# Attention with the exponentials as the stationary operand of the value product, queries in two halves, three score buffers

### What is the reference?

```python
def _L0_attn_ref(hidden_states, wq_a, q_a_norm_w, wq_b, wkv_a, kv_a_norm_w, wkv_b, wo):
    ...  # NH = 16 heads; q_nope, q_pe, compressed_kv, k_pe are 64 wide, SEQ = 2048, HID = 2048
    q = rms_norm(hidden_states @ wq_a, q_a_norm_w) @ wq_b
    ckv = hidden_states @ wkv_a
    kv = rms_norm(compressed_kv, kv_a_norm_w) @ wkv_b
    q_pe = apply_rope(q_pe, cos, sin)
    k_pe = apply_rope(k_pe, cos, sin)
    query_states = jnp.concatenate([q_nope, q_pe], axis=-1)
    key_states = jnp.concatenate([k_nope, k_pe], axis=-1)
    attn = jnp.einsum('bhqd,bhkd->bhqk', query_states, key_states) * SOFTMAX_SCALE
    attn = jax.nn.softmax(attn.astype(jnp.float32), axis=-1).astype(query_states.dtype)
    out = jnp.einsum('bhqk,bhkd->bhqd', attn, value_states)
    out = out.transpose(0, 2, 1, 3).reshape(b, s, NH * V_DIM)
    return out @ wo

x = x + _layernorm(_L0_attn_ref(_layernorm(x), ...))
x = x + _layernorm(_L0_ffn_ref(_layernorm(x), ...))
```

### What was edited?

A unit is now half of the queries (512) of one head against one key tile; the halves are the outer order, the heads the inner, so that all heads of the first half come before the second. An exponential still covers 1024 columns, but these are two successive key tiles of one half and head. There are three score buffers. In the value product, `eS` is loaded as weights in blocks of 128 queries, and the 65 value columns stream through; the sums come with the queries on partitions and the denominator in a column of its own. VectorE multiplies them by the inverse into `Ob`, and a DMA transposes `Ob` for each pair of heads into `woL`. The flip and the spreading on TensorE, `O_s` and `den_b` go. The queries of the unit after the next are made in the sums' buffer that is free. The projection of tile 0 no longer splits off the last pair of heads, and one exponential comes ahead of the last latents.

```diff
+NU = 2 * NH * RT_F
+W = 2
+NG = -(-NU // W)
 NE = 6
 LAG = 3
+NS = 3
+NOB = 4
...
-        psS = [PS2.enter_context(nc.psum_tensor(f"psS{i}", [128, 1024], F32)) for i in range(2)]
-        psO = [PS2.enter_context(nc.psum_tensor(f"psO{i}", [128, 512], F32)) for i in range(3)]
-        psPr = PS2.enter_context(nc.psum_tensor("psPr", [128, 512], F32))
+        psS = [PS2.enter_context(nc.psum_tensor(f"psS{i}", [128, W * 512], F32)) for i in range(NS)]
+        psO = [PS2.enter_context(nc.psum_tensor(f"psO{i}", [128, 512], F32)) for i in range(2)]
...
+            for pi in range(NH):
+                c, p = divmod(pi, NH // 2)
+                sp.wait_ge(v_ob, 2 * pi + 2)
+                sp.dma_start_transpose(
+                    out=woL[p][:, c * 512:(c + 1) * 512].rearrange("p (t r) -> p t r", r=128),
+                    in_=Ob[pi % NOB][:, :]).then_inc(d_ob[pi % NOB], 16)
...
+            def query_a(i):
+                c, h = divmod(i, NH)
+                mm = te.matmul(psO[(i + 1) % 2][:, :], wqbaug_b[:, h * 192:h * 192 + 128],
                                rqT[:, c * 512:(c + 1) * 512], start=True, stop=True)
+                if i >= 3:
+                    mm._wait_ge(v_ob, i - 2)
                 mm.then_inc(t_Qa, 1)
...
-            def den_flip(h):
...
-            def rec_spread(h, half):
...
+            def scores(e):
+                for j, u in enumerate(range(e * W, min((e + 1) * W, NU))):
+                    i, kt = divmod(u, RT_F)
+                    if kt == 0:
+                        te.wait_ge(v_qx, i + 1)
+                    mm = te.matmul(psS[e % NS][:, j * 512:(j + 1) * 512],
+                                   cT[:, kt * 128:(kt + 1) * 128], QX[i % 3][:, :],
+                                   start=True, stop=True)
+
+                    if j == 0 and e >= NS:
+                        mm._wait_ge(a_exp, e - NS + 1)
                 mm.then_inc(t_S, 1)
...
+            def attend(e):
+                for j, u in enumerate(range(e * W, min((e + 1) * W, NU))):
+                    i, kt = divmod(u, RT_F)
+                    h = i % NH
+                    if kt == 0:
+                        if i == 0:
+                            te.wait_ge(v_VL, 2 * GR)
+                        elif i + 1 < 2 * NH:
+                            te.wait_ge(v_qx, i + 2)
+                        else:
+                            te.wait_ge(v_ob, i - 1)
+                    for t in range(4):
+                        mm = te.matmul(psO[i % 2][:, t * 65:(t + 1) * 65],
+                                       eS[e % NE][:, j * 512 + t * 128:j * 512 + (t + 1) * 128],
+                                       Vsb[kt][:, h * 65:(h + 1) * 65], start=(kt == 0 and t == 0),
+                                       stop=(kt == RT_F - 1), skip_group_check=True)
                     if kt == RT_F - 1:
                         mm.then_inc(t_O, 1)
+                    if kt == 4 and i + 2 < 2 * NH:
+                        query_a(i + 2)
+                    if kt == 9 and i + 2 < 2 * NH:
+                        query_b(i + 2)
...
+            values(RT_F - GR)
+            done = 0
+            for e in range(1, NG):
+                scores(e)
+                if e < GR:
+                    values(RT_F - GR + e)
+                else:
+
+                    for g in range(done, min(done + 2, e - LAG + 1)):
+                        attend(g)
+                        done = g + 1
+            for g in range(done, NG):
+                te.wait_ge(a_exp, g + 1)
                 attend(g)
...
-            te.wait_ge(v_wol, 2 * (NH - 2))
-            project_part(0, psW, 0, range(7))
-            project_part(0, psW, 1, range(7))
-            den_flip(NH - 1)
-            project_part(0, psW, 2, range(7))
-            rec_spread(NH - 1, 0)
-            project_part(0, psW, 3, range(7))
-            rec_spread(NH - 1, 1)
-
-            te.wait_ge(v_wol, 2 * NH - 1)
-            for c in range(4):
-                project_part(0, psW, c, [7]).then_inc(t_W, 1)
-            te.wait_ge(v_wol, 2 * NH)
+            for i in range(NOB):
+                te.wait_ge(d_ob[i], 16 * (NH // 2 // NOB))
+            project_out(0, psW)
+            te.wait_ge(v_ob, 2 * NH)
             project_out(1, psF)
...
+            def exponential(e):
+
+                n = min(W, NU - e * W) * 512
+                ac.activation(eS[e % NE][:, 0:n], psS[e % NS][:, 0:n], AF.Exp,
+                              scale=SCALE).then_inc(a_exp, 1)._wait_ge(t_S, e + 1)
+
+            exponential(0)
             inv_rms(RT_F // GR - 1)
...
+            for e in range(1, NG):
+                exponential(e)
...
+            def heads_out(i):
+                pi, ph = divmod(i, 2)
+                ps3 = psO[i % 2][:, 0:260].rearrange("p (t k) -> p t k", k=65)
                 ve.wait_ge(t_O, i + 1)
...
+                n = vs.after(ve.reciprocal(rec[ph][:, :].rearrange("p (t k) -> p t k", k=1),
+                                           ps3[:, :, 64:65]))
+
+                if ph == 0 and pi >= NOB:
+                    ve.wait_ge(d_ob[pi % NOB], 16 * (pi // NOB))
+                ve.wait_ge(vs.sem, n)
+                ve.tensor_tensor(
+                    Ob[pi % NOB][:, :].rearrange("p (t k) -> p t k", k=128)[:, :, ph * 64:(ph + 1) * 64],
+                    ps3[:, :, 0:64], bass.AP(rec[ph], 0, [[4, 128], [1, 4], [0, 64]]),
+                    ALU.mult).then_inc(v_ob, 1)
...
+            for i in range(2 * NH):
+                if i >= 1:
+                    heads_out(i - 1)
+                if i + 2 < 2 * NH:
+                    query(i + 2, psO[(i + 1) % 2], psO[(i + 1) % 2])
+            heads_out(2 * NH - 1)
```

More of the change, by code:

```diff
@@ L150, in build_full @@
         ones_b = always.take("ones_b", [128, 128])
-        ones_f = always.take("ones_f", [128, 1])
         brow_b = always.take("brow_b", [128, D])
@@ L172, in build_full @@
         amem = Stretch(nc, kmem.at, SB_HI)
[L173 to L177, removed]
+        QX = [amem.take(f"QX{i}", [128, 512]) for i in range(3)]
+        eS = [amem.take(f"eS{i}", [128, W * 512]) for i in range(NE)]
+        Ob = [amem.take(f"Ob{i}", [128, 512]) for i in range(NOB)]
+        rec = [amem.take(f"rec{i}", [128, 4], F32) for i in range(2)]
         u_s = amem.take("u_s", [64, 512], F32)
@@ L261, in build_full @@
         d_last = sem("d_last")
+        d_ob = [sem(f"d_ob{i}") for i in range(NOB)]
         p_eps, p_V1, p_blk = sem("p_eps"), sem("p_V1"), sem("p_blk")
@@ L270, in build_full @@
         p_row = sem("p_row")
-        t_wqk, v_wqk, p_one, v_den = sem("t_wqk"), sem("v_wqk"), sem("p_one"), sem("v_den")
-        v_den0 = sem("v_den0")
+        t_wqk, v_wqk, p_one = sem("t_wqk"), sem("v_wqk"), sem("p_one")
         t_S, t_O, t_Qa, t_Qb = sem("t_S"), sem("t_O"), sem("t_Qa"), sem("t_Qb")
-        t_den, t_BC, a_exp = sem("t_den"), sem("t_BC"), sem("a_exp")
-        v_qa, v_qx, v_oev, v_rec, v_wol = sem("v_qa"), sem("v_qx"), sem("v_oev"), sem("v_rec"), sem("v_wol")
+        a_exp = sem("a_exp")
+        v_qa, v_qx, v_ob = sem("v_qa"), sem("v_qx"), sem("v_ob")
         t_W, v_mvb, a_rb, v_x1 = sem("t_W"), sem("v_mvb"), sem("a_rb"), sem("v_x1")
@@ L308, in _sync @@
                     load(rt + NXT)
[L311 to L315, removed]
+            for pi in range(NH):
[4 more added lines that the diff above has]
+                    in_=Ob[pi % NOB][:, :]).then_inc(d_ob[pi % NOB], 16)
+                if pi == NH - 2:
+                    sp.wait_ge(v_qx, 2 * NH)
+                    for q in range(2):
+                        sp.dma_start(out=xr[q][:, :],
+                                     in_=x_full[q * 128:(q + 1) * 128, :]).then_inc(d_xr[q], 16)
+            sp.wait_ge(t_S, NG)
+            sp.wait_ge(t_O, 2 * NH)
+            for q in range(2, NX):
                 sp.dma_start(out=xr[q][:, :],
@@ L369, in _pool @@
             pl.wait_ge(p_blk, 3)
-            pl.memset(ones_f[:, :], 1.0).then_inc(p_one, 1)
+            pl.memset(rqT[64:128, :], 0.0).then_inc(p_one, 1)
             pl.wait_ge(p_one, 1)
-            pl.memset(rqT[64:128, :], 0.0).then_inc(p_one, 1)
+            pl.memset(wqbaug_b[64:128, :], 0.0).then_inc(p_one, 1)
             pl.wait_ge(p_one, 2)
-            pl.memset(wqbaug_b[64:128, :], 0.0).then_inc(p_one, 1)
+            pl.memset(wqbaug_b[0:64, NH * 192:], 0.0).then_inc(p_one, 1)
             pl.wait_ge(p_one, 3)
-            pl.memset(wqbaug_b[0:64, NH * 192:], 0.0).then_inc(p_one, 1)
-            pl.wait_ge(p_one, 4)
             for rt in range(RT_F):
@@ L470, in _tensor @@
             te.wait_ge(v_wqk, 1)
-            te.wait_ge(p_one, 4)
+            te.wait_ge(p_one, 3)
             te.wait_ge(v_ct, RT_O // GR)
-            for c in range(2):
-                te.matmul(psP[c][:, 0:512], wqbaug_b[:, 0:128], rqT[:, c * 512:(c + 1) * 512],
+            for h in range(2):
+                te.matmul(psP[h][:, 0:512], wqbaug_b[:, h * 192:h * 192 + 128], rqT[:, 0:512],
```

(148 more changed lines are left out.)

### What did one profiled run look like?

One profiled execution on the slowest core, in us unless ns is written; L12 is line 12 of the kernel. 1 busy time (PEld: TensorE's weight loads), 2 busy tenths in 40 slices (PEclk: granted clock), 3 DMA queues, 4 the chain that ended last, 5 costly groups with the idle time before them and its releaser, 6 DMA issues.

```text
span 642.9 us, 7476 instructions; the slowest of 8 cores (634.8 to 642.9 us)
## 1 busy us (share of the span) xinstructions
PE 506.4 (79%) x2496; PEld 223.2 (35%) x2496; DVE 364.5 (57%) x656; ACT 341.0 (53%) x426; POOL 24.6 (4%) x59
## 2 busy tenths in 40 slices
PE   0000644638899999999999999984999999999974
PEld 0000211213244444444444444442444444444431
DVE  1612444444466666666666666358386686686633
ACT  0512183741699999999999999901021021022011
POOL 8000000000600000000000000000000000000000
PEclk9999958577799999999999999996999999999978
DMA  7999877721899993000000001251132432312311
GB/s 180 257 188 241 255 189 203 131 46 20 130 164 172 170 165 55 1 1 1 1 1 0 2 2 39 93 197 33 34 132 54 143 132 49 83 66 44 88 66 65
DMA packets 64534, 62.55 MB, mean 97 GB/s; under 512 B 54448, under 2 KB 56496, under 8 KB 60528
## 3 DMA queue, kind: packets, MB, share of 16 engines
q1 hardware_dynamic: 55264, 46.15, 27.0%
q0 software_dynamic: 9232, 15.93, 16.8%
HBM read 57.03 MB, written 8.39 MB: 102 GB/s over the span
## 4 chain that ended last, share of the span: by engine, by line
PE 74%; DVE 7%; SPq 6%; DMA 4%; issue 4%; ACT 4%; DVEq 0%; ACTq 0%
PE psS L531 18%; PE psF L612 17%; PE psO L544 17%; PE psW L589 7%; SPq L303 5%; PE psA L413 3%; DMA slab<-lnb 2%; PE psB L413 2%; DMA xtmp<-x_full 2%; DVE st L823 2%; PE psPr L486 1%; PE psX L441 1%; ACT lnb L691 1%; PE psPr L500 1%; PE psPr L521 1%
## 5 line engine op out<-in xcount | busy, mean ns | idle before, releaser
L750 ACT ACTIVATE eS<-psS 128x1024 bf16<-128x1024 f32 x256 | 245.1, 1027 | 11.9 <-PE psS L531 9.6
L531 PE MATMUL psS<-QX,cT 128*128 128x512 bf16 x512 | 154.0, 383 | 2.8 <-DVE cT L859 2.8
L544 PE MATMUL psO<-eS,V 128*65 128x512 bf16 x512 | 152.6, 380 | 0.6 <-ACT eS L750 0.6
L612 PE MATMUL psF<-Wt,lnT 128*128 128x512 bf16 x512 | 119.4, 389 | 3.8 <-DVE xr L1066 3.8
L544 PEld LDWEIGHTS psO<-eS,V 128*65 128x65 bf16 x512 | 57.1, 112 | 60.3 <-DVE O_s L905 3.9
L413 PE MATMUL psA<-slab,wqkva_b 128*128 128x512 bf16 x64 | 22.5, 529 | 66.0 <-DMA slab<-lnb 65.8
L612 PEld LDWEIGHTS psF<-Wt,lnT 128*128 128x128 bf16 x512 | 50.8, 100 | 66.2 <-issue 9.8
L531 PEld LDWEIGHTS psS<-QX,cT 128*128 128x128 bf16 x512 | 42.1, 98 | 52.1 <-ACT eS L750 27.1
L589 PE MATMUL psW<-wo_b,woL 128*128 128x512 bf16 x224 | 50.0, 379 | 3.4 <-ACT a_sb L775 3.4
L1049 DVE BATCH_NORM_STATS2 st6f<-psF 128x6 f32<-128x512 f32 x32 | 21.5, 692 | 50.3 <-PE psF L625 50.3
L823 DVE BATCH_NORM_STATS2 st<-xtmp 128x6 f32<-128x512 f32 x64 | 39.5, 679 | 17.6 <-DMA xtmp<-x_full 17.2
(11 more groups left out here) (117 smaller groups left out, 453.7 us busy)
## 6 DMA issues: line engine op xcount, KB each, us to landing
xtmp<-x_full SPq DMA_DIRECT2D x16, 1024.0 KB, 7.6
Wt<-wt POOLq DMA_DIRECT2D x16, 512.0 KB, 52.3
xr<-x_full SPq DMA_DIRECT2D x8, 1024.0 KB, 6.7
out<-xr SPq DMA_DIRECT2D x7, 1024.0 KB, 3.9
wo_b<-wo POOLq DMA_DIRECT2D x1, 4096.0 KB, 30.9
wqkva_b<-wqkva POOLq DMA_DIRECT2D x1, 1024.0 KB, 38.1
out<-xr SPq DMA_DIRECT2D x4, 256.0 KB, 2.7
agw_b<-agw POOLq DMA_DIRECT2D x1, 544.0 KB, 75.9
```

The lines of the kernel that those rows point to most:

```text
L531: mm = te.matmul(psS[g % 2][:, c * 512:(c + 1) * 512], cT[:, kt * 128:(kt + 1) * 128], QX[h % 2][:, c * 512:(c + 1) * 512], start=True, st ...
L544: mm = te.matmul(psO[i % 3][0:65, :], Vsb[kt][:, h * 65:(h + 1) * 65], eS[g % NE][:, c * 512:(c + 1) * 512], start=(kt == 0), stop=(kt == ...
L612: te.matmul(psF[:, c * 512:(c + 1) * 512], lnT2[q % 2][:, t * 128:(t + 1) * 128], Wt_sb[t][:, c * 512:(c + 1) * 512], start=(t == 0), stop ...
L750: ac.activation(eS[g % NE][:, :], psS[g % 2][:, :], AF.Exp, scale=SCALE).then_inc(a_exp, 1)._wait_ge(t_S, g + 1)
```

### What were the times without the change?

| | |
|---|---|
| median of three runs | 641.95 us (641.45 to 643.29) |
| the profiled execution: time, span of its slowest core | 644.46 us, 642.9 us |
| mean granted TensorE clock of that core | 0.935 |
| busy: TensorE matmul, weight load | 506.4 us (79%), 223.2 us (35%) |
| busy: VectorE, ScalarE | 364.5 us (57%), 341.0 us (53%) |
| 260 to 300 us: TensorE, ScalarE, VectorE busy, clock | 40.00, 38.92, 26.53 us of 40, 1.00 |

### What was expected?

The prediction took ScalarE's exponentials (245 us) as nearly the limit, with TensorE running ahead after the change. 642 us less 6 of idle time and 4 at the end gave 632 us, range 627 to 638.

### Did it help?

The edit saved 2.7% of the run time.

The changed kernel takes 625.37 us (median, 623.73 to 625.99), the kernel before 642.48 us beside it: a ratio of 0.973 (0.971 to 0.976), 17.1 us less. The profiled execution took 623.73 us, with a span of 622.2 us on its slowest core and a mean granted clock of 0.935, as before.

A forecast was written before the change was run, and what follows sets the result against it.

The forecast's parts named there:

- 10 were forecast: Whole kernel: 6 us of ScalarE idle time in the attention stage plus 4 us at the end, from 642 us.
- ScalarE's 245 us stay: Attention stage: the change keeps 256 exponentials of 1024 columns, 0.957 us each, so ScalarE's busy time stays 245 us.
- 6 us of ScalarE's idle time back: Attention stage: 6 of 9.6 us idle behind the scores return; some at the start stays, as values await the last latents.
- with three score buffers: Attention stage: TensorE, at probably near 0.78 us a step, runs ahead with three score buffers, and ScalarE goes without gaps.
- a pair of weight load and 65-column matmul costs 0.03 us: Value product on TensorE, eight pairs a step: 0.03 us a pair if the load hides, 0.06 if not.
- the slower outcome that rested on 98 ns: Value loads each hold TensorE 98 ns: 1.28 us a step, about 720 us in all; slower outcomes together 0.07.
- The end was right: After the last exponential: tile 0's last statistics about 8.5 us later instead of 12.7, 4 us less; its queries finish earlier.

### Why was the prediction too small: TensorE set the pace, and ScalarE's own is 0.917 us?

The kernel became 17.1 us faster; 10 were forecast. The main cause is that TensorE had more to do per head than ScalarE, and the change took it away. Before, a head's 16 exponentials took 15.69 us (0.981 us each), and the chain of waits through them was TensorE alone: 16 steps of 0.865 us, 1.1 us of query matmuls, and 0.7 us for flipping denominators and spreading their inverses. After, 250 exponentials in a row took 229.28 us, 0.917 us each, and ScalarE never waited in them. For 256 that is 0.064 x 256 = 16.4 us.

**The term that was mis-sized: "ScalarE's 245 us stay".** The prediction divided ScalarE's busy time by the count, took 0.957 us as the price of one exponential, and hoped for idle time only. But 0.957 us was a mean of two cases. Where its scores lie ready, an exponential follows the one before after 0.917 us, and their records overlap by a tenth of a microsecond. Where they come late, the overlap is lost and the whole record of 1.02 us counts, so that up to 0.1 us of lateness stands in the profile as busy time. The same 256 exponentials were busy for 235.4 us after the change: 9.7 of the 245.1 us were such lateness. The trace of before had it to read: late in the stage, in steps of the last head without queries, flip and spreading, the scores came every 0.915 us and TensorE waited for ScalarE.

A page of the Trainium skill, "ScalarE: Activation LUTs" (section "What ACT_TABLE_LOAD costs"), gives 186 ns + 0.833 ns an element for an activation with immediate scale and bias, and an overlap of 93 ns back to back. For 1024 columns that would be an estimate of 1039 ns, and 946 ns in a row. The trace agrees that neighbours overlap, and both of its times, 1.02 and 0.917 us, lie 2 to 3% under these; the measurement decides.

**The idle time came back as forecast.** The prediction expected 6 us of ScalarE's idle time back, and some at the start of the stage to stay. From the first steady exponential to the last one's end the idle time fell from 10.1 us to 4.1. From 180 us on, 6.4 us before became nothing; at the start, where values and latents are still being made, 3.7 became 4.1, and after the change, too, the first exponentials came 1.93 us apart. In the same stretch the busy time fell from 245.1 to 234.4 us (one exponential now runs ahead of it). So the stage's 16.7 us are 6.0 of idle time, as forecast, and 10.7 of busy time, for which the forecast had nothing.

**Not the third buffer.** The prediction let TensorE run ahead "with three score buffers". With only two in use, the changed kernel took 622.5 us and had the same 229.28 us for 250 exponentials. A third buffer pays only where TensorE is the limit: with values loaded as weights and the old load on TensorE, three buffers gave 0.956 us an exponential and 632.9 us, two 0.977 us and 638.2 us. That last run has the changed kernel's units and order of halves but the old load and two buffers, and at 0.977 us it is close to the 0.981 of the kernel before: the regrouping itself is not what made the stage faster.

**Not the faster value product either, by itself.** The prediction was right that a pair of weight load and 65-column matmul costs 0.03 us, and that a record of 98 ns for the load isn't what it costs; the slower outcome that rested on 98 ns didn't come, and the granted clock in the stage stayed at 1.00. The Trainium skill, "TensorE: Matmul & The Clock Gate" (section "Step-by-step: what each phase is for"), says that a load can be pulled ahead of matmuls in flight, and the trace agrees: four loads start together with a matmul of 512 columns, and their four pairs then take 0.12 us. But these columns were more than was needed. With values loaded as weights as before, three buffers, and nothing in the place of flip, spreading and division, the kernel took 624.3 us, 0.919 us an exponential; with 768 repeated columns of query matmuls per half head in the place of flip and spreading it took 632.9 us. Whether two buffers would do without the faster value product was not run. What counts is that the sums come with queries on partitions, so that the denominator is a column beside them, and VectorE divides without TensorE's help. Both runs leave the division out, and the flip and spreading themselves were not put back: matmuls of the same length stood in for them. So these runs show which load was too much, and that the new order is what spares it is read from the code.

**The end was right.** The prediction had tile 0's last statistics 8.5 us after the last exponential instead of 12.7, by a projection that doesn't wait for the last heads; it was 8.6, and the part of the span after the last exponential shrank by 4.5 us. Two things share in this. With the sums copied undivided, without transposes, tile 0 waited for all heads and its statistics still came after 9.5 us: most of the gain is there once the chain of denominators and inverses is gone. But with the transposes the outer order of halves is needed: when tile 0 was made to wait for all of them, the statistics came after 14.2 to 14.3 us, later than before the change. TensorE stood still for 3.46 us, the first sixteen projection matmuls took 6.03 us instead of 3.61 at about half the granted clock, the part after the last exponential grew by about 6 us in the mean over the cores, and the kernel took 627.3 us.

16.7 us from the stage and 4.5 from the end, less 0.5 at the start, are the 20.7 between the two profiled spans; the medians differ by 17.1, since the profiled execution lay above the median before and below it after.

### What carries over to other kernels?

Busy time over count is not an engine's price per instruction when instructions overlap: look for a stretch where its inputs are surely ready, and take the distance between starts there, over many of them. When two engines run at nearly the same pace, sum the work of each over a whole period (a head, not a step), small helper matmuls included; what lies above the other's pace is what a change can give back. An added buffer helped here when the two engines waited for each other in turn, and was worth nothing once TensorE had room.

### What did the hardware show that was not expected?

- Exponentials of 1024 columns with ready inputs follow each other after 0.917 us, while the record of a late one is 1.02 us; in the changed kernel the records are 1.8 us long in the mean, with one starting while the one before still runs, and with two score buffers 1.07 us at the same pace. Neither length is a cost.
- A wait of 3.46 us after the attention was followed by a granted clock of 0.53, about the 1.2 GHz level, in the first matmuls after it: sixteen of 512 columns took 6.03 us there, and 3.61 us in the changed kernel, which goes on without that wait.
